# A two-layer graph network on one core: weights applied before the product with the matrix, or to its sums

## What was changed

The products with the matrix are made of the normalised rows themselves, and the weights are applied to each finished sum. What comes out of that has rows on partitions, and so layer norm, bias, relu and the result are worked out there; biases come as rows. The first 1024 rows of `x` are loaded and normalised in two halves, and the last result is worked out and stored in two. An accumulator is opened by its first matmul. The centre of the diff (DVE is VectorE, PE TensorE, ACT ScalarE, pool GpSimd):

```diff
 # loads (sync)
-            for i in range(3):
-                sp.dma_start(x_norm[:, chunk_cols(i)], x_rows[i]).then_inc(rows_loaded[i], 16)
-            ...
+            for q in range(2):
+                sp.dma_start(x_raw[:, cols(q)], x_rows[0, :, cols(q)]).then_inc(half_loaded[q], 16)
 # TensorE
-            def g0(i):
-                ...
-                make_g(g0_ps, h_bufs[i % 2], w0_sb[:, 1])
-            def centre(c):
-                ...
-            def x1_variance(c):
-                ...
-            def open_acc(acc):
-                for half in range(HALVES):
-                    nc.tensor.matmul(acc[:, half * BANK:half * BANK + 2], zeros[:], zeros[:, 0:2],
-                                     start=True, stop=False, skip_group_check=True)
+            def apply_weights(c):
+                pe.wait_ge(sum_ready, c + 1)
+                if c:
+                    pe.wait_ge(applied_saved, c)
+                ...
+                by_weights(work_ps, s_buf, w_layer[chunks[c][0]]).then_inc(applied, 1)
-                                    start=blk.kind == EXTRA and u == 0 and (w, a) == (g_high, a_high),
+                                    start=opens and u == 0 and (w, a) == (g_high, a_high),
                 elif c < CHUNKS:
                     if slab == 2:
-                        centre(c - 1)
-                    if slab == 7:
-                        x1_variance(c - 1)
-                    if slab == 11:
-                        g1(c - 1)
+                        apply_weights(c - 1)
                     ...
-                elif CHUNKS < c <= 2 * CHUNKS:
-                    if slab == (10 if ends_with_extra(c - 1) else 4):
-                        g2(c - 1)
+                elif c > CHUNKS:
+                    if slab == (10 if ends_with_extra(c - 1) else 2):
+                        apply_weights(c - 1)
-            turn(0)
-            pe.wait_ge(consts_loaded, 16 * 6)
-            g0(0)
-            self_term(0)
-            turn(1)
-            g0(1)
+            for half in range(HALVES):            # behind all chunks
+                pe.wait_ge(sum_ready, final + 1 + half)
+                ...
+                by_weights(work_ps, s_buf, w_layer[2], HALF_CHUNK[half]).then_inc(applied, 1)
 # ScalarE: first sweep
-            def save_g0(i): ...
-            def relu_and_squares(c): ...
+            def save_self(i): ...
+            def save_sum(c):
+                act.wait_ge(slab_used, SLABS * lead_ends[c])
+                if c:
+                    act.wait_ge(applied, c)
+                nc.scalar.activation(s_buf[:], lead_acc[:, c % 2], ACT.Copy).then_inc(sum_ready, 1)
 # VectorE: first sweep (chunk 1; in chunks 2 to 7 at slabs 7, 8, 11, 12 and 14)
-                    if slab == 15 and c < CHUNKS:
-                        save_g1(c - 1)
+                        if slab == 7:
+                            first_output(0)
+                        if slab == 9:
+                            ...
+                            nc.vector.tensor_tensor(x_buf[:, 0], x_buf[:, 0], x_raw[:, chunk_cols(0)], ALU.add
+                                                    ).then_inc(first_x1_has_x, 1)
+                        if slab == 11:
+                            ...
+                            plus_bias(x_buf[:, 0], 0).then_inc(first_x1_ready, 1)
+                        if slab == 13:
+                            x1_stats(0, HALF_CHUNK[0])
+                        if slab == 15:
+                            x1_stats(0, HALF_CHUNK[1])
+                            variance(ln1_unit(0), range(SLABS))
+                        if slab == 18:
+                            row_shift(ln1_unit(0), range(SLABS))
+                        if slab == 26:
+                            base_plus_x(1)
+                        if slab == 28:
+                            ...
+                            plus_bias(base[:, chunk_cols(1)], 0).then_inc(base_ready, 2)
 # last sweep: GpSimd's addition goes, VectorE has two more operations for each chunk
-            def add_x1(c):                                           # pool
-                ...
-                nc.gpsimd.tensor_tensor(h_bufs[c % 2][:], h_bufs[c % 2][:], x1_place(c), ALU.add
-                                        ).then_inc(out_ready, 1)
+                    if slab == (13 if ends_with_extra(c - 1) else 5):  # dve
+                        add_bias(c - 1)
+                    if slab == 6 and c > 2 * CHUNKS:
+                        relu_plus_x1(c - 1).then_inc(out_ready, 1)
+            def relu_plus_x1(c, some=slice(0, R), late=0):
+                ...
+                return nc.vector.scalar_tensor_tensor(out=o_buf[:, c % 2, some], in0=o_buf[:, c % 2, some], scalar=0.0,
+                                                      in1=x1_place(c)[:, some], op0=ALU.max, op1=ALU.add)
```

More of the change, by code:

```diff
@@ L134, in straight_blocks, with ln_unit, ln1_unit @@
     return CHUNKS if c == 0 else 2 if c < 2 * CHUNKS else 1
+HALF_CHUNK = range(SLABS // 2), range(SLABS // 2, SLABS)
+def ln_unit(i):
+    return i + 1
+def ln1_unit(c):
+    return CHUNKS + 1 + c
+UNITS = 2 * CHUNKS + 1
 def g_count(sweep, j, kind):
@@ L156, in build @@
                                                      if blk[-1] == EXTRA))
+    final = len(chunks) - 1
     def ends_with_extra(c):
@@ L242, in build @@
         slab_used = sem("slab_used")
+        half_loaded = [sem(f"half_loaded{q}") for q in range(2)]
         rows_loaded = [sem(f"rows_loaded{i}") for i in range(CHUNKS)]
-        x_t_loaded = [sem(f"x_t_loaded{i}") for i in range(CHUNKS)]
         x1_stored = [sem(f"x1_stored{p}") for p in range(2)]
@@ L252, in build @@
         shift_ready = sem("shift_ready")
[L253 removed]
+        h_ready = sem("h_ready")
         turned = sem("turned")
[L255 to L260, removed]
+        turned_saved = sem("turned_saved")
         self_product = sem("self_product")
[L262 removed]
+        self_saved = sem("self_saved")
+        base_has_x = sem("base_has_x")
+        base_ready = sem("base_ready")
+        first_x1_has_x = sem("first_x1_has_x")
         sum_ready = sem("sum_ready")
+        applied = sem("applied")
+        applied_saved = sem("applied_saved")
+        first_x1_ready = sem("first_x1_ready")
         side_saved = sem("side_saved")
         extra_saved = sem("extra_saved")
[L266 removed]
         out_ready = sem("out_ready")
+        out_stored = [sem(f"out_stored{p}") for p in range(2)]
         last_out_ready = sem("last_out_ready")
[L269 removed]
+        last_out_stored = sem("last_out_stored")
         block = ctx.enter_context(nc.Block())
@@ L274, in cols, with weights, bias_rows, by_slab @@
             return slice(half * BANK, (half + 1) * BANK)
-        turned_ps, g0_ps, self_ps = work_ps[:], side_acc, lead_acc[:, 1]
-        early_tiles = [g_all[:, 1, (CHUNKS - PER_TILE * (v + 1)) * R:(CHUNKS - PER_TILE * v) * R].rearrange(
+        def weights(q):
+            return consts_sb[:, q * F:(q + 1) * F]
+        w_self, w_layer = weights(0), [weights(1), weights(2), weights(3)]
+        def bias_rows(sweep):
+            return weights(4 + sweep).unsqueeze(1).to_broadcast([P, SLABS, F])
+        def by_slab(rows):
+            return rows.rearrange("p (s f) -> p s f", f=F)
+        early_tiles = [h_all[:, 1, (CHUNKS - PER_TILE * (v + 1)) * R:(CHUNKS - PER_TILE * v) * R].rearrange(
             "p (s r) -> p s r", r=R) for v in range(TILES)]
@@ L364, in _ @@
-            sp.dma_start(base[:, chunk_cols(0)], x_t[0]).then_inc(x_t_loaded[0], 16)
+            for q in range(2):
+                sp.dma_start(x_raw[:, cols(q)], x_rows[0, :, cols(q)]).then_inc(half_loaded[q], 16)
             for c in range(len(chunks)):
                 run_chunk(sp, c, load_block)
+            for half in range(HALVES):
+                sp.wait_ge(last_out_ready, half + 1)
+                sp.dma_start(out_rows[chunks[final][1], :, cols(half)], o_buf[:, final % 2, cols(half)]
+                             ).then_inc(last_out_stored, 16)
@@ L380, in _ @@
[L380 to L386, removed]
@@ L387, in _ @@
-            nc.gpsimd.memset(zeros[:], 0.0).then_inc(consts_set, 1)
-            for i in range(1, CHUNKS):
+            nc.gpsimd.memset(eps_col[:], EPS).then_inc(eps_set, 1)
+            pool.dma_start(x_raw[:, chunk_cols(1)], x_rows[1]).then_inc(rows_loaded[1], 16)
+            pool.dma_start(consts_sb[:], consts).then_inc(consts_loaded, 16)
+            nc.gpsimd.memset(identity[:], 0.0).then_inc(identity_set, 1)
+            pool.wait_ge(identity_set, 1)
+            nc.gpsimd.affine_select(out=identity[:], in_=identity[:], compare_op=ALU.not_equal, fill=1.0,
+                                    base=0, pattern=[[-1, P]], channel_multiplier=1).then_inc(identity_set, 1)
@@ L389, in _ @@
+            for i in range(2, CHUNKS):
                 if i >= 3:
-                    pool.wait_ge(g_saved, i - 2)
```

(220 more changed lines are left out.)

328 lines of the change are left out of this document (145 added, 183 removed).

## The computation

```python
h = maximum(layernorm(x), 0)
x = x + h @ W[:, :128].T + (adj @ h) @ W[:, 128:].T + b      # L0
h = maximum(layernorm(x), 0)
g = relu(adj @ (h @ W1) + b1)                                 # L1
x = x + relu(adj @ (g @ W2) + b2)
```

## Baseline

| | |
|---|---|
| time, median of 3 runs | 2234.63 us (2234.13 to 2235.6) |
| the profiled execution | span 2231.1 us in the profile; no time of its own is on the page |
| TensorE busy | 2196.2 us, 98% |
| VectorE busy | 1642.9 us, 74% |
| ScalarE busy | 1409.9 us, 63% |
| GpSimd busy | 40.7 us, 2% |
| moved by DMA | 600.10 MB, 269 GB/s |
| clock granted to TensorE | 0.9 or more of full speed in each of 40 slices |

### One profiled run, no edit

One profiled execution on the slowest core, in us unless ns is written; L12 is line 12 of the kernel. 1 busy time (PEld: TensorE's weight loads), 2 busy tenths in 40 slices (PEclk: granted clock), 3 DMA queues, 4 the chain that ended last, 5 costly groups with the idle time before them and its releaser, 6 DMA issues.

```text
span 2231.1 us, 27668 instructions
## 1 busy us (share of the span) xinstructions
PE 2196.2 (98%) x9932; PEld 1806.4 (81%) x9932; DVE 1642.9 (74%) x1594; ACT 1409.9 (63%) x1510; POOL 40.7 (2%) x56
## 2 busy tenths in 40 slices
PE   7999999999999999999999999999999999999997
PEld 5788888888888888888888888888888888888875
DVE  7887887776766565666786868686777768677697
ACT  7877766675655554555675757575666656556575
POOL 1000000000000000000000000000000000000012
PEclk9999999999999999999999999999999999999999
DMA  8887877676766565666776767676777767778795
GB/s 330 314 329 297 335 298 297 250 304 238 271 224 258 209 251 188 225 226 236 278 294 247 272 257 274 253 282 245 264 262 266 267 240 295 263 278 306 289 346 198
DMA packets 86032, 600.10 MB, mean 269 GB/s; under 512 B 9920, under 2 KB 10432, under 8 KB 15296
## 3 DMA queue, kind: packets, MB, share of 16 engines
q1 hardware_dynamic: 80480, 577.02, 69.5%
q0 software_dynamic: 5472, 22.02, 2.6%
HBM read 590.61 MB, written 8.39 MB: 268 GB/s over the span
## 4 chain that ended last, share of the span: by engine, by line
PE 93%; ACT 2%; DVE 2%; DMA 1%; issue 1%; POOL 0%; ACTq 0%; DVEq 0%
PE lead_acc L806 49%; PE side_acc L806 27%; PE work_ps L806 13%; DVE a_rest L616 1%; PE work_ps L765 1%; DMA a_ring<-in_adj_t 1%; ACT a_high L472 1%; PE work_ps L750 1%; PE work_ps L758 1%; ACT part L436 1%; PE side_acc L765 0%; PE lead_acc L740 0%; DVE stats L566 0%; PE work_ps L723 0%; ACT squares L501 0%
## 5 line engine op out<-in xcount | busy, mean ns | idle before, releaser
L616 DVE TENSOR_TENSOR a_rest<-a_ring,a_high 128x1024 fp32r<-128x1024 f32 x1096 | 1325.3, 1231 | 543.9 <-ACT a_high L472 533.1
L472 ACT ACTIVATE a_high<-a_ring 128x1024 fp32r<-128x1024 f32 x1096 | 1150.8, 1058 | 783.9 <-PE side_acc L806 662.0
L806 PE MATMUL lead_acc<-a_high,g_high 128*128 128x512 f32 x1744 | 550.6, 397 | 11.5 <-DVE a_rest L616 9.2
L806 PE MATMUL lead_acc<-a_rest,g_high 128*128 128x512 f32 x1744 | 537.7, 389 | 0.0
L806 PE MATMUL lead_acc<-a_high,g_rest 128*128 128x512 f32 x1744 | 537.3, 389 | 0.0
L806 PEld LDWEIGHTS lead_acc<-a_high,g_high 128*128 128x128 f32 x1744 | 321.3, 188 | 85.0 <-DVE a_rest L616 14.9
L806 PEld LDWEIGHTS lead_acc<-a_rest,g_high 128*128 128x128 f32 x1744 | 327.4, 188 | 69.0
L806 PEld LDWEIGHTS lead_acc<-a_high,g_rest 128*128 128x128 f32 x1744 | 327.4, 188 | 68.8
L806 PE MATMUL side_acc<-a_high,g_high 128*128 128x512 f32 x896 | 276.4, 390 | 0.0
L806 PE MATMUL side_acc<-a_rest,g_high 128*128 128x512 f32 x896 | 275.9, 389 | 0.0
L806 PE MATMUL side_acc<-a_high,g_rest 128*128 128x512 f32 x896 | 275.9, 389 | 0.0
(11 more groups left out here) (70 smaller groups left out, 472.4 us busy)
## 6 DMA issues: line engine op xcount, KB each, us to landing
a_ring<-in_adj_t SPq DMA_DIRECT2D x548, 1024.0 KB, 4.9
x_t<-x_buf POOLq DMA_DIRECT2D x8, 512.0 KB, 6.5
g_all<-in_adj_t POOLq DMA_DIRECT2D x4, 1024.0 KB, 5.7
g_all<-in_x_t POOLq DMA_DIRECT2D x7, 512.0 KB, 7.6
g_all<-x_t POOLq DMA_DIRECT2D x6, 512.0 KB, 3.6
part<-in_x_rows POOLq DMA_DIRECT2D x5, 512.0 KB, 6.8
out_t<-h_buf POOLq DMA_DIRECT2D x4, 512.0 KB, 3.8
out_t<-squares POOLq DMA_DIRECT2D x4, 512.0 KB, 3.7
```

The source lines that it names most:

```text
L472: nc.scalar.activation(a_high[:, u % DEPTH], slab_of(blk, u), ACT.Copy).then_inc(high_ready, 1)
L616: rest = nc.vector.tensor_tensor(a_rest[:, u % DEPTH], slab_of(blk, u), a_high[:, u % DEPTH].bitcast(F32), ALU.subtract)
L806: mm = nc.tensor.matmul(acc[:, cols(half)], w[:, g, u], a[:, u % DEPTH, cols(half)], start=blk.kind == EXTRA and u == 0 and (w, a) == (g_h ...
```

## Forecast, written ahead of the run

The prediction took TensorE as the limit from 100 to 2000 us. It summed 2234.6 - 27 (first sweep) - 4 (openings) - 15 (start) + 2 (VectorE burst) + 8 (last sweep) = 2199 us, range 2184 to 2213 us.

## Measured

Run time went down by 1.1%.

The changed kernel takes 2209.51 us (median of 4 runs, 2208.87 to 2209.83), the kernel before in the same comparison 2234.38 us. The ratio is 0.9889, with a 95% interval of 0.9877 to 0.9902: 24.9 us less. The forecast was 2199 us, 35 us less, with a range of 2184 to 2213 us. The profiled span falls from 2231.1 to 2207.7 us, by 23.4.

What follows compares the result with a forecast made beforehand.

Steps and rivals of the forecast that it cites:

- what TensorE no longer does comes off the time: From 100 to 2000 us, TensorE is busy in all 400 of 400 us, so work removed from it shortens the time.
- the first sweep: Centring product and variances column go, one product with weights stays: 3.4 us for each of 8 chunks, 27 us less.
- the start: First product with the matrix at 11.5 us instead of 23.90; with the first chunk's lost g0 products, 15 us less in all.
- the last sweep: Each of 7 later chunks gets two more VectorE operations, loses GpSimd's addition, takes about 1.2 us more: 8 us more.
- the tail: At the kernel's end: more steps in halves, claimed to come out even.
- a burst of VectorE work: VectorE's burst of additions in chunk 1, where there is no slack, gives back about 2 us.
- strongest way to a slower kernel: New VectorE operations not hidden behind TensorE: 8 x 6 = 48 us lost, 17 in the last sweep, 2254 us; slower 0.04.
- the slow remainder: In the last sweep, one remainder took twice as long beside GpSimd's addition, which goes; counted within about 1.2 us more a chunk.
- 38 openings of accumulators: Openings of accumulators that go, at about 0.1 us each: 4 us less.
- The second sweep: Exchanges one product for another; no gain of its own was counted.

## Looking back

### Why the prediction was right in direction, and its gain 10 us too large

The measured 24.9 us less has this main cause: TensorE sets the pace from 240 to 2000 us, and work that it no longer has there comes off the time (13.2 us in chunks 2 to 7); besides, the first product with the matrix begins at 12.95 us in place of 23.90. With two products put back in each of six chunks the kernel took 2231.49 us, 22.0 more or 1.83 us for each product. With the whole first chunk normalised, transposed and multiplied by its self weights ahead of the first product again, it took 2217.8 us, 8.3 more, some 2 us of them a wait for the constants. That step of the prediction, that what TensorE no longer does comes off the time, was right, and the price too: it counted 1.7 us for a product.

That the sum came within its range is in part luck. The first sweep gave 15 us less than counted and the start 6 less, while the last sweep and the tail came out 11 us better than counted.

The term that failed most is the first sweep. 27 us were counted for its 8 chunks, 3.4 each, less 2 us for a burst of VectorE work; chunks 1 to 7 together gave 10.2. The price of the products was sound, but VectorE's new operations in chunks 2 to 7 were taken to be hidden, because VectorE is idle for a third of the stretch. That share is an average over two kinds of blocks. Before the change, two blocks that feed one accumulator each, and below them one block that feeds two (length, then TensorE, its weight loads, VectorE, ScalarE):

```profile
464.74:486.57 21.83, 21.83 (x100) 17.90 (x98) 19.95 (x19) 18.64 (x20) 0.00 (x0) 1.00 0.86 339
410.34:432.10 21.76, 21.76 (x98) 18.02 (x96) 13.30 (x12) 9.99 (x11) 0.00 (x0) 1.00 0.67 247
```

In the first kind VectorE is busy 91% of the time: a slab takes TensorE 1.36 us and VectorE 1.22, and 0.68 us more for each half of the small operand. Most of the slack lies in blocks that feed two, where VectorE is busy 61%. The change put x1 and its statistics, 3.5 us, at slabs 7 and 8, on the border between the two kinds, and 6.4 us into three blocks of one accumulator in chunk 1. With that work moved by two slabs in chunks 2 to 7, and two additions of chunk 1 done in chunk 0, the kernel took 2198.82 us, 10.7 less: over two thirds of what this sweep fell short. The prediction had named exactly this as its strongest way to a slower kernel, and dismissed it by the average. Even so moved, some 4 us are still lost in chunk 1 against the product count, and almost 5 us in the last block of chunk 7, which takes 15.71 us where one accumulator takes 10.9; neither was tried.

The start and chunk 0 were counted at 15 us and gave 8.6. The first product was put at 11.5 us and came at 12.95: the first matrix tile landed only at 9.89. In five other profiles with the same start the tile landed between 10.27 and 11.16 and the first product came at 13.33 to 14.22, so that this landing also moves one run against another by up to 1.3 us. And chunk 0 became 2.3 us longer where 2.6 shorter was counted. That ScalarE holds it was right; but a block fell only from 15.3 to 15.9 us to 15.26, and of the two transposes and the products that used to be done ahead of the first block a part now lies in the last two, which grew from 23.7 to 28.5 us together. With two slabs of rows normalised in one ScalarE operation, half as many in each later block, a block fell to 14.15 us and the kernel to 2202.71, so the share of ScalarE is shown.

The last sweep was to cost 8 us and cost nothing (-0.1). The count of VectorE's operations was right: it is busy 97 us of 100. What was missed in size is the addition on GpSimd that went. Before, TensorE waited 8.3 us in this sweep for remainders, and one more product for each chunk now fills that time: TensorE's 12.68 us a chunk set the pace. With the addition put back on GpSimd, a remainder beside it took 2.60 us again, ScalarE's relu held up the next split, and the kernel took 2217.4 us, 7.9 more. Three additions of 1.2 us and eight remainders of 1.22, 13.4 us with their ends overlapped by about 0.1 us each, just fit into TensorE's 12.68 us a chunk. The prediction knew of the slow remainder and priced it too low.

The tail was to come out even and became 3.3 us shorter. The halves took no time off the steps: from TensorE's last product with the matrix to VectorE's last operation 4.7 us pass, where 3.7 did. The gain is that GpSimd no longer stands at the end: with the last two stores issued by GpSimd again the kernel took 2213.29 us, 3.8 more. GpSimd closes its part of the program with a DRAIN instruction, which then runs for 2.9 us behind the landing of the last store; with SyncE storing, GpSimd's DRAIN (2.8 us from 2200.6 us on) passes beside VectorE's last operations, and SyncE's own takes 7 ns. The Trainium skill, "DMA: Bandwidth & Descriptors", section "Specifications", gives a first byte latency of about 1 us by GpSimd's queue and 0.6 us by SyncE's. No run here shows that latency by itself; the 3.8 us measured are far more than the 0.4 between them, and some 3.0 of them lie behind the last bytes moved.

The 4 us for the 38 openings of accumulators can't be read apart in the first sweep, and in the last they lie beside TensorE's waits. The second sweep, which lost 15 of the 38 and otherwise exchanged one product for another, gave 1.1 us, some 0.07 us for each where 0.1 was counted.

### What to carry to other kernels

An engine's idle share over a long stretch says nothing of the block in which new work is put: compare the two engines slab by slab there, and put a burst where the slab that TensorE works on is long. Work that leaves TensorE is paid in full only as long as the engines that feed it keep their lead; moving VectorE's burst by two slabs and two additions into an earlier chunk was worth half of what twelve products cost. Look at which engine issues the last store and waits for it: what that engine does to close its program stands alone at the end.

### What the runs showed of the hardware that was not expected

With the last stores in GpSimd's queue the program ended 3.8 us after the last bytes had moved, with SyncE's 0.8 us: GpSimd's closing DRAIN instruction took 2.9 us there (3.16 us in the kernel before, 2.76 in the changed one), SyncE's 7 ns. A VectorE subtraction of 128 x 1024 from SBUF that met a GpSimd addition took 2.60 us in place of 1.21; VectorE alone, busy 97% of a stretch, kept 1.22.
